# Gate products in column groups, softmax sums and low halves on POOL, and the experts' weighted sum over three engines

**Profile.** The page is one execution under the profiler, slowest core; times in us unless marked ns, Lnnn a source line. Parts: engine busy times, 40 slices in busy tenths (PEclk is TensorE's granted clock), DMA queues, the critical chain, the costliest instruction groups (busy, mean ns, idle before and its releaser), DMA issues. The chain is left out here.

```text
span 317.7 us, 4653 instructions; the slowest of 8 cores (312.9 to 317.7 us)
## 1 busy us (share of the span) xinstructions
PE 263.5 (83%) x1588; PEld 191.5 (60%) x1588; DVE 216.8 (68%) x606; ACT 133.2 (42%) x253; POOL 79.8 (25%) x85
## 2 busy tenths in 40 slices
PE   8977999999957999999999665839779998877740
PEld 3433899997744788888888623526454554442440
DVE  2586656999984887888887994938975571045851
ACT  1199146545312547464566502111043547714410
POOL 3100005836430344503113100383533001100200
PEclk9999999999979999999999795877975999997995
DMA  5989897000000000000000000277754000000001
GB/s 160 258 249 249 210 340 279 2 1 2 0 1 2 0 0 3 1 2 1 0 2 0 1 0 2 45 177 174 185 122 97 0 4 3 2 0 0 0 0 39
DMA packets 15547, 20.75 MB, mean 65 GB/s; under 512 B 3584, under 2 KB 9744, under 8 KB 15520
## 3 DMA queue, kind: packets, MB, share of 16 engines
q1 hardware_dynamic: 14160, 18.98, 21.9%
q10 hardware_dynamic: 1360, 1.45, 1.9%
HBM read 13.80 MB, written 0.26 MB: 44 GB/s over the span
## 5 line engine op out<-in xcount | busy, mean ns | idle before, releaser
L90 PE MATMUL bank<-ballast 128*128 128x512 bf16 x158 | 39.3, 397 | 1.4 <-POOL ballast L173 1.4
L848 PE MATMUL bank<-own_w_raw,own_ffn_product 128*128 128x128 f32 x256 | 35.7, 286 | 2.6 <-ACT Z L887 2.2
L848 PEld LDWEIGHTS bank<-own_w_raw,own_ffn_product 128*128 128x128 f32 x256 | 34.1, 200 | 4.9 <-issue 2.6
L1385 DVE TENSOR_REDUCE own_la_latent_peak<-bank 128x1 f32<-128x512 f32 (+3 forms) x44 | 26.9, 637 | 13.6 <-PE bank L1232 13.3
L819 PE MATMUL bank<-XT_high,own_w_high 128*128 128x512 f32 x64 | 28.9, 452 | 4.6 <-PEq L157 3.2
L1344 ACT ACTIVATE own_la_prob<-bank 128x512 f32<-128x512 f32 (+1 forms) x44 | 23.2, 559 | 18.6 <-PE bank L1254 12.2
L930 POOL TENSOR_TENSOR own_ffn_product<-own_ffn_silu,own_ffn_raised 128x512 f32<-128x512 f32 x12 | 15.5, 1289 | 60.2 <-ACT own_ffn_raised L903 59.8
L90 PEld LDWEIGHTS bank<-ballast 128*128 128x128 bf16 x158 | 15.9, 104 | 18.6 <-issue 3.8
L1229 PE MATMUL bank<-own_la_stack 96*128 96x512 f32 (+3 forms) x64 | 21.5, 410 | 6.7 <-DMA own_la_stack<-own_la_parts 4.9
L897 ACT ACTIVATE own_ffn_silu<-bank 128x512 f32<-128x512 f32 x32 | 18.7, 601 | 18.8 <-PE bank L819 18.4
L819 PE MATMUL bank<-XT_high,own_w_low 128*128 128x512 f32 x64 | 25.7, 401 | 0.0
(11 more groups left out here) (328 smaller groups left out, 564.3 us busy)
## 6 DMA issues: line engine op xcount, KB each, us to landing
own_w_raw<-in_ffn_w SPq DMA_DIRECT2D x8, 768.0 KB, 14.8
own_la_stack<-own_la_parts SPq DMA_DIRECT2D x20, 128.0 KB, 2.4
own_la_stack<-Z SPq DMA_DIRECT2D x20, 128.0 KB, 2.6
X<-in_x SPq DMA_DIRECT2D x8, 256.0 KB, 6.7
w_wqT<-in_wqT SPq DMA_DIRECT2D x1, 512.0 KB, 7.4
w_wk<-in_wk SPq DMA_DIRECT2D x1, 512.0 KB, 7.5
w_wv<-in_wv SPq DMA_DIRECT2D x1, 512.0 KB, 8.6
w_wo<-in_wo SPq DMA_DIRECT2D x1, 512.0 KB, 8.9
```

The lines of the kernel that those rows point to most:

```text
L90: self.nc.tensor.matmul(bank[:, :], self.ballast[:, 0:P], self.ballast[:, :], start=True, stop=True)
L848: last = nc.tensor.matmul(bank[Y][:, t * P:(t + 1) * P], product[n % RING][:, t * P:(t + 1) * P], down[:, e, c, :], start=(c == 0 and t == ...
L1385: v.tensor_reduce(peak[:, heads[0]:heads[0] + n, t], bank[banks[j % len(banks)]][:, 0:n * nk].rearrange("p (h k) -> p h k", h=n), AX, ALU. ...
```

**Starting point.**

- time, median of 3 runs: 320.44 us (320.29 to 321.19)
- the profiled execution's own time, and its span on the slowest core: 319.55 us, 317.7 us
- spans of the 8 cores: 312.9 to 317.7 us
- PE busy: 263.5 us (83%)
- DVE busy: 216.8 us (68%)
- ACT busy: 133.2 us (42%)
- POOL busy: 79.8 us (25%)

**Task.**

```python
# x: (8, 512, 128); 16 heads of 64; 8 chunk summaries per batch
scores = where(allowed, einsum('bhtd,bhcd->bhtc', q, k) * scale, -inf)
attn = softmax(scores); x = x + (einsum('bhtc,bhcd->bhtd', attn, v)) @ Wo + bo
# dense experts on xf = layernorm(x) as rows, E = 8
pi = sinkhorn(-(xf @ gate_W.T))            # 20 iterations, over rows and columns
_, top_idx = top_k(pi, 2)
y = einsum('enf,edf->end', silu(g) * u, W_down)   # g, u: xf times W_gate, W_up
for k in range(2): out = out + y[top_idx[:, k], n_ar] * pi[:, k:k + 1]
```

**Patch.** In the front the router's products of four batches become four products whose outputs lie in four groups of 32 partitions of one bank (two such sets, made after the tokens are turned), copied by ACT, turned by PE and taken by DVE; the first additions of the softmax sums and the low halves of the latent operands go from DVE to POOL, for which ACT makes a whole copy beside the high half; four of the weights' low halves move from the front into the dense experts. Eight ballast products follow the front. At the experts' end ACT scales the outputs of experts 0 to 2, POOL that of expert 3, PE adds the four, DVE keeps 4 to 7 and adds the sum; two helper tiles lie in a PSUM bank; the normalised tiles are handed over tile by tile and turned in two halves, and the ballast there has 18 products and another place.

```diff
@@ -51,7 +51,7 @@
-SPLIT_EARLY = B
+SPLIT_EARLY = B // 2
@@ -131,24 +131,27 @@
-    gate, gate_scale, bo_share = sb("gate", [P, E0]), sb("gate_scale", [P, NT]), sb("bo_share", [P, 1])
+    gate, gate_scale, bo_share = sb("gate", [P, VW]), sb("gate_scale", [P, NT]), sb("bo_share", [P, 1])
...
+    by_four, by_two = sb("by_four", wide[:2] + [4]), ring("by_two", 2, wide[:2] + [2])
+    kept = sb("kept_gates", [P, 2, T])
...
-    logits = [bank[GATES][:, i * NT * E0:(i + 1) * NT * E0].rearrange("p (n e) -> p n e", e=E0) for i in range(2)]
+    logits = bank[GATES][:, NT * E0:2 * NT * E0].rearrange("p (n e) -> p n e", e=E0)
+    TURNED_GATES = (SCORE[2], GATES)
@@ -171,24 +174,44 @@
+            g.memset(gate[:, :], 0.0).then_inc(S["ballast"], 1)
+            def divide(b):
+                pool.wait_ge(S["inverted"], b + 1)
+                g.tensor_tensor(s[b % RING], s[b % RING], total[b % 2][:, :].unsqueeze(2).to_broadcast(wide), ALU.mult).then_inc(S["divided"], 1)
+            def halve(b):
+                pool.wait_ge(S["exped"], b + 1)
+                g.tensor_tensor(by_four[:], s[b % RING][:, :, 0:4], s[b % RING][:, :, 4:8], ALU.add).then_inc(S["halved"], 1)
+                pool.wait_ge(S["halved"], 2 * b + 1)
+                if b >= 2:
+                    pool.wait_ge(S["inverted"], b - 1)
+                g.tensor_tensor(by_two[b % 2][:], by_four[:, :, 0:2], by_four[:, :, 2:4], ALU.add).then_inc(S["halved"], 1)
-                r = b % RING
-                pool.wait_ge(S["inverted"], b + 1)
-                g.tensor_tensor(s[r], s[r], total[r][:, :].unsqueeze(2).to_broadcast(wide), ALU.mult).then_inc(S["divided"], 1)
-                p.split["low"](pool, b)
-                if b % 2 and b // 2 < fold["swaps"]:
+                if b:
+                    divide(b - 1)
+                halve(b)
+                if b % 2 == 0:
+                    p.split["low"](pool, b // 2)
+                elif b // 2 < fold["swaps"]:
-            g.tensor_copy(p.expert_of[:], p.expert_rows[:])
+            divide(B - 1)
+            g.tensor_copy(p.expert_of[:], p.expert_rows[:])
+            for i in range(4):
+                fold["pool_set"](pool, i)
+            fold["pool_last"](pool)
...
@@ -199,13 +222,21 @@
-            def gate_products(b):
-                if b == 0:
-                    pe.wait_ge(S["gate_ready"], 1)
+            def gate_products(half):
+                pe.wait_ge(S["gate_ready"], 1)
+                pe.wait_ge(S["copied"], B // 2 * (half + 1))
+                for i in range(B // 2):
+                    b = B // 2 * half + i
+                    last = nc.tensor.matmul(bank[(OWN_TURN, GATES)[half]][VW * i:VW * (i + 1), :], gate[:, :], p.XT[:, b * T:(b + 1) * T], start=True, stop=True)
+                last.then_inc(S["gates_out"], 1)
+            def turn_gates(half):
+                pe.wait_ge(S["gates_kept"], half + 1)
                 for t in range(TT):
-                    nc.tensor.matmul(logits[0][:, b * TT + t, :], tokens(b, t), gate[:, :], start=True, stop=True)
+                    last = nc.tensor.transpose(bank[TURNED_GATES[half]][:, t * P:(t + 1) * P], kept[:, half, t * P:(t + 1) * P], p.ident[:, :])
+                last.then_inc(S["gates_turned"], 1)
@@ -216,6 +247,9 @@
                 p.keep_running(bank[VALUES], 4)
+                if b == B // 2 + 1:
+                    gate_products(0)
+            gate_products(1)
@@ -229,6 +263,8 @@
             summaries("wv", VALUES)
+            for half in range(2):
+                turn_gates(half)
@@ -246,6 +282,7 @@
+                    pe.wait_ge(S["gates_taken"], 2)
@@ -253,7 +290,6 @@
                 for t in range(TT):
-                gate_products(b)
...
@@ -313,6 +349,7 @@
+            p.keep_running(bank[0], 8)
...
@@ -351,6 +388,9 @@
+            for half in range(2):
+                act.wait_ge(S["gates_out"], half + 1)
+                a(kept[:, half, :], bank[(OWN_TURN, GATES)[half]][:, :], ACT.Copy).then_inc(S["gates_kept"], 1)
@@ -444,7 +484,8 @@
-                    v.scalar_tensor_tensor(out=gate[:, :], in0=bank[GATES][:, 0:E0], scalar=-1.0 / (D * SHARE), in1=p.gateT[:, :], op0=ALU.mult, op1=ALU.add)\
+                    dve.wait_ge(S["ballast"], 2)
+                    v.scalar_tensor_tensor(out=gate[:, 0:E0], in0=bank[GATES][:, 0:E0], scalar=-1.0 / (D * SHARE), in1=p.gateT[:, :], op0=ALU.mult, op1=ALU.add)\
...
@@ -472,6 +514,10 @@
             place(1, bank[VALUES], w["bv"], vbd4)
+            for half in range(2):
+                dve.wait_ge(S["gates_turned"], half + 1)
+                of_half = p.la[:, half * NT // 2:(half + 1) * NT // 2, :].rearrange("p (b t) e -> p t b e", t=TT)
+                v.tensor_copy(of_half, bank[TURNED_GATES[half]][:, :].rearrange("p (t b x) -> p t b x", t=TT, x=VW)[:, :, :, 0:E0]).then_inc(S["gates_taken"], 1)
@@ -486,10 +532,11 @@
             def invert(b):
-                r = b % RING
-                dve.wait_ge(S["exped"], b + 1)
-                c.link(v.tensor_reduce(total[r][:, :], s[r], AX, ALU.add))
-                v.reciprocal(total[r][:, :], total[r][:, :]).then_inc(S["inverted"], 1)
+                dve.wait_ge(S["halved"], 2 * b + 2)
+                if b >= 2:
+                    dve.wait_ge(S["divided"], b - 1)
+                c.link(v.tensor_tensor(total[b % 2][:, :], by_two[b % 2][:, :, 0], by_two[b % 2][:, :, 1], ALU.add))
+                v.reciprocal(total[b % 2][:, :], total[b % 2][:, :]).then_inc(S["inverted"], 1)
@@ -502,6 +549,9 @@
                 if n < B:
+                if n == 0:
+                    dve.wait_ge(S["gates_taken"], 2)
+                    v.tensor_tensor(p.la[:], p.la[:], by_tile(gate_scale[:, :]), ALU.mult)
@@ -518,24 +568,16 @@
...
-            c.link(v.tensor_tensor(p.la[:], logits[0], by_tile(gate_scale[:, :]), ALU.mult))
-            c.link(v.tensor_tensor(p.la[:], p.la[:], logits[1], ALU.add))
+            c.link(v.tensor_tensor(p.la[:], p.la[:], logits, ALU.add))
...
-            fold["dve_last"](dve)
...
@@ -562,7 +605,7 @@
     def pe_set(pe, n):
-            pe.wait_ge(low_ready, 1)
+            pe.wait_ge(high_ready, 2)
@@ -586,7 +629,10 @@
     def act_set(act, n):
-        nc.scalar.activation(p.to_latent["high"][:, n, :], bank[of_set[n]][:, :], ACT.Copy).then_inc(high_ready, 1)
+        if n >= 2:
+            act.wait_ge(low_ready, n - 1)
+        for part in (p.to_latent["high"][:, n, :], whole[n % 2][:, :]):
+            nc.scalar.activation(part, bank[of_set[n]][:, :], ACT.Copy).then_inc(high_ready, 1)
@@ -596,22 +642,22 @@
-        nc.scalar.activation(p.to_value["high"][:, :], value, ACT.Copy).then_inc(high_ready, 1)
-    def dve_set(dve, n):
-        dve.wait_ge(high_ready, n + 1)
-        nc.vector.tensor_tensor(p.to_latent["low"][:, n, :], bank[of_set[n]][:, :], p.to_latent["high"][:, n, :].bitcast(F32), ALU.subtract)\
-            .then_inc(low_ready, 1)
-    def dve_last(dve):
-        dve.wait_ge(high_ready, len(sets) + 1)
-        dve.wait_ge(swap_ready, 1)
-        nc.vector.tensor_tensor(p.latent_bias[:, :], bias[:, 0:4 * NG], w["offsets"][:, :], ALU.add)
-        nc.vector.tensor_tensor(p.to_value["low"][:, :], value, p.to_value["high"][:, :].bitcast(F32), ALU.subtract)
-        nc.vector.tensor_tensor(p.value_bias[:, :], offset, w["l2ob"][:, :], ALU.add)
+        for part, source in ((p.to_value["high"][:, :], value), (whole_value[:, :], value), (p.latent_bias[:, :], bias[:, 0:4 * NG]),
+                             (p.value_bias[:, :], offset)):
+            nc.scalar.activation(part, source, ACT.Copy).then_inc(high_ready, 1)
+    def pool_set(pool, n):
+        pool.wait_ge(high_ready, 2 * n + 2)
+        nc.gpsimd.tensor_tensor(p.to_latent["low"][:, n, :], whole[n % 2][:, :], p.to_latent["high"][:, n, :].bitcast(F32), ALU.subtract).then_inc(low_ready, 1)
+    def pool_last(pool):
+        pool.wait_ge(high_ready, 2 * len(sets) + 4)
+        nc.gpsimd.tensor_tensor(p.to_value["low"][:, :], whole_value[:, :], p.to_value["high"][:, :].bitcast(F32), ALU.subtract)
+        nc.gpsimd.tensor_tensor(p.latent_bias[:, :], p.latent_bias[:, :], w["offsets"][:, :], ALU.add)
+        nc.gpsimd.tensor_tensor(p.value_bias[:, :], p.value_bias[:, :], w["l2ob"][:, :], ALU.add)
...
@@ -781,14 +827,15 @@
-    tmp = {"first": [sb(f"first{k}", [P, TT, E0]) for k in range(TOP)], "place": sb("place", [P, TT, E0]), "starts": sb("starts", [P, TT, E0]),
-           "row": sb("row", [P, TT])}
+    first, second = (bank[7][:, 256 + i * 64:256 + i * 64 + TT * E0].rearrange("p (t e) -> p t e", e=E0) for i in range(TOP))
+    tmp = {"first": (first, second), "place": sb("place", [P, TT, E0])[:], "starts": sb("starts", [P, TT, E0]), "row": bank[7][:, 448:448 + TT]}
+    BY_ACT, WEIGHED_BY_POOL, SUM, HALVES = (0, 1, 2), 3, 0, (Y, UP[2])
...
@@ -869,11 +916,19 @@
-            p.keep_running(bank[0], 20)
-            pe.wait_ge(S["normed"], 1)
+            for i, e in enumerate((*BY_ACT, WEIGHED_BY_POOL)):
```

(100 more changed lines are left out.)

8 lines of the change are left out of this document (2 added, 6 removed).

**After the run.** Run time went down by 1.5%.

The changed kernel takes 315.68 us (median) against 320.81 us for the kernel before. Each has one much longer execution (343.6 us, in which the cores of one die ran at a lower granted clock, and 334.3 us), and some of the experiments have such executions too; all comparisons leave them out. The others took 315.44 to 315.69 us against 320.29 to 321.19 us: a ratio of 0.9849, 95% interval 0.9801 to 0.9897, so about 5 us faster.

A forecast was written before the change was run, and what follows sets the result against it. VectorE was taken to pace the attention front (39.33 of 42 us busy) and to be alone with the experts' weighted sum. Gains of 3.0 + 1.4 + 2.2 + 1.0 + 1.0 = 8.6 us off 320.4 gave 311.8, told as 312.0 us, range 308.0 to 316.0.

The forecast's parts named there:

- five terms: Gains summed over the kernel: front 3.0, ballast 1.4, experts' sum 2.2, hand-over 1.0, later clock 1.0; 8.6 us together.
- the attention front: Attention front, paced by VectorE: lighter VectorE work, less what first score and queues give back, gains 3 us.
- 6.8 us off VectorE: Front: additions replacing reductions save 3.4 us, five low halves to POOL 3.0, one scaling into idle time 0.4.
- 2.1 us more ahead of the first score: Front's start: eight wide gate products with their transposes and copy, estimated at 2.1 us.
- The gate products side by side: Front: TensorE loses 64 narrow products; eight wide ones replace them ahead of the first score, 2.1 us there.
- The ballast behind the front: After the front: eight ballast products keep TensorE at 2.4 GHz where the granted clock was 0.75; 1.4 us gained.
- The experts' sum over three engines: Dense experts' end: VectorE's 32 multiply-adds fall to 16 plus an addition; 2.2 us counted of 4 saved.
- Hand-over by tiles: After the dense experts: handing over by tiles replaces waiting for all four; 1.0 us gained.
- the clock of the latent projections: From 196 to 203 us: a later ballast should lift the 0.65 granted clock; 1.0 us gained.
- The strongest way to end slower: Gate work delays first score 2.1 us or more, POOL paces batches, experts' sum runs slow: about 322.5 us; slower 0.04.
- POOL's chain of halving and dividing: Front, part of the slower case: this chain paces the batches instead of VectorE; whole case about 322.5 us.
- the sum at the low clock: Experts' end, part of the slower case: the sum's products run at low clock behind ScalarE; whole case about 322.5 us.

**Why the prediction was right in its outcome and wrong about the front.**

The forecast of 312.0 us with a range of 308.0 to 316.0 holds the measured 315.68 us, 0.3 us inside its upper end, and faster was right. The sum was not: 8.6 us were forecast and about 5 came. One of the five terms failed, the attention front. It accounts for 3.3 us of the difference, and the other four came to 5.9 us on the slowest core where 5.6 were forecast. That they add up so closely is in part luck, as two of them are made of other parts than the prediction thought.

- **The attention front, 3.0 us forecast, none found.** This is the step that failed. From the averaged sums to the first expert product the cores take 58.63 us before and 58.79 us after, and with the old front put into the changed kernel the time stays at 314.92 and 316.15 us. The prediction counted 6.8 us off VectorE, which was saturated there, 2.1 us more ahead of the first score, and queues at the end that give back most of the rest. The 2.1 us were about right (1.83), though the kernel before has 32 narrow products, not 64 (the trace has each in two passes). What failed is the price of what VectorE keeps. Of the 6.8 us only 3.7 left it (39.33 us busy from 50 to 92 us before, 35.66 after), and none in the eight batches themselves (28.12 us busy before, 28.20 after). Work moved to POOL came back on VectorE: small operations that it kept, with SBUF operands alone, were held while POOL subtracted 128x512 tiles. Two additions of 0.22 us took 1.17 and 1.27 us, a scaling of four columns 1.20, one of 32 columns 1.21, each ending just after POOL's 1.27 us operation. With these subtractions taken off POOL, and the low parts left out, VectorE was busy for 25.18 us in the eight batches and the front took 56.03 us, 2.76 us less, and that is 2.6 us under the front before: the 3.0 us that were forecast, nearly whole. The reduction that the change replaced reads one operand from SBUF; it took 677 ns in the mean over all eight, at one of them beside such a subtraction of POOL with 0.68 us. The Trainium skill's page "SBUF — State Buffer", section "Who interferes with whom", says that VectorE and GpSimd share a pair of SBUF ports as an exclusive lock, which VectorE takes with two SBUF inputs (against a GpSimd operation that reads SBUF) or in a two-port mode, while a reduction does not contend. The traces agree with it for these four and for the reduction, and most plainly at the end of the experts: beside the same product of POOL (128x512, 1.27 us) VectorE's operation of 32 columns took 1.20 us with all operands in SBUF and 0.20 us with one of them in PSUM. They differ for one addition of 0.22 us out of SBUF, which on all eight cores ran inside POOL's scaling of 128x256 by a constant (0.90 us).
- **The gate products side by side** are neutral. They cost 1.84 us ahead of the first score and give 1.67 us back over the eight batches; with the old narrow products in the changed kernel the front took 58.66 us and the kernel 315.15 and 315.86 us.
- **The ballast behind the front, 1.4 us forecast.** The stretch that it acts on went from 11.29 to 9.91 us on the slowest core. Without it, two of three executions took 317.9 and 318.0 us instead of 315.7, the third 315.67. TensorE had idled 3.22 us before that stretch, now 1.32 us.
- **The experts' sum over three engines, 2.2 us forecast.** From the weights to the end of the sum it is 2.34 us less on four cores, the slowest among them, and 0.83 us less on the others. Only 1.74 and 0.23 us of this come from the sharing: with the sum on VectorE alone the changed kernel took 9.39 us for it, already 0.6 us less than the kernel before. These 0.6 us are VectorE's last product of the experts, which now comes ahead of the weights, in the 1.0 us that the operation of 32 columns above no longer loses. The prediction did not count this. On the other four cores the last 32 expert products took 5.44 us instead of 3.81, so that TensorE's additions began 3.6 us after the weights instead of 2.0. ScalarE's scalings were shorter than assumed (3.62 us for twelve, not 5.8), and VectorE waited for TensorE.
- **Hand-over by tiles, 1.0 us, and the clock of the latent projections, 1.0 us,** measured 1.39 and, on the slowest core, 0.83 us (median of the cores 1.5). The second belongs to the shared sum as much as to the ballast's place: with the sum back on VectorE alone these projections ran at a granted clock of 0.61 on one core, where the changed kernel has 1.00, and the kernel took 317.04 and 318.12 us.

The main cause of the measured 5 us is thus the end of the dense experts with what follows it: with the whole front put back as it was, and only the ballast kept behind it, the kernel still took 314.92 and 316.15 us. On the slowest core 2.34 + 1.38 + 0.83 us come from there and 1.38 us from the ballast, 5.9 us in all; its front began 1.15 us later than the slowest core's before and took 0.31 us longer, which leaves 4.5 of the 4.7 us by which the spans differ (317.7 and 313.0 us).

The strongest way to end slower named POOL's chain of halving and dividing and the sum at the low clock. Both are in the traces: the first as one wait of 1.09 us for the halved sums, the second on four cores, whose last expert products ahead of the sum took 5.44 us instead of 3.81 (granted clock 0.79 to 0.84 from 176 to 184 us, 1.00 on the other four). Neither was large enough.

What stays open: which part of the loop's remaining 30 us would pay next was not tried, and why some cores come to the experts' end at the lower clock and others not is seen but not explained.

**What to carry to other kernels.**

Work moved from a saturated VectorE to GpSimd can come back: here four VectorE operations of 0.17 to 0.22 us, with two operands in SBUF or a plain scaling out of SBUF, took about 1.2 us where a GpSimd subtraction of 1.27 us had just begun, while a reduction beside such a subtraction kept its 0.68 us. Look in the timeline for small VectorE operations that end just after a long GpSimd one, price them at GpSimd's length, and see whether one of their operands can lie in PSUM. An experiment on GpSimd's work is read from VectorE's busy time, not from GpSimd's. At the end of a stage that TensorE would sit out, giving it a share of the work paid twice here, as the next stage begins with products, and it came to them at a higher granted clock. And on eight cores the slowest one counts: a ballast that did nothing on five of eight cores paid because it removed the worst case.

**What the runs showed of the hardware that was not expected.**

- VectorE operations with all operands in SBUF were held for up to 1.05 us by GpSimd's subtractions (0.22 us became 1.17 and 1.27, 0.17 became 1.20, 0.18 became 1.21), four times in one front, at the same places on all eight cores.
- With one operand and the result in PSUM, a VectorE operation of 128x32 took 0.20 us beside a GpSimd product of 128x512 (1.27 us); with all in SBUF it took 1.20 us beside the same product.
- Four fp32 products of 128x512 with 32 output rows each, in four groups of partitions of one bank, took 1.06 us together (eight passes, 603 ns each in the mean, side by side), against 1.02 us for one product with 128 rows.
- In one execution of the kernel before, TensorE idled 3.22 us ahead of the experts; the granted clock in the six us behind it was 0.50 on core 3 and 0.75 on core 5, and the stretch took 12.77 and 11.29 us, while five other cores took 9.91 us, the time that all eight need with the ballast.
